# Rotary partners of q and k: swapped between neighbour partitions by DMA instead of projected a second time

### What does this kernel compute?

```python
def rotate_half(x):
    x1, x2 = jnp.split(x, 2, axis=-1)
    return jnp.concatenate([-x2, x1], axis=-1)
...
    q = q * cos * scale + rotate_half(q) * sin * scale
    k = k * cos / scale + rotate_half(k) * sin / scale
...
    h = shift_token(x)
    qkv = h @ wqkv
    q, k, v = jnp.split(qkv, 3, axis=-1)
...
    q = l2norm(q) * qs
    k = l2norm(k) * ksc
    q, k = rotary_xpos(q, k)
    o = local_attention(q, k, v)
    x = x + o @ wo
...
    h = a * jax.nn.gelu(g, approximate=False)
    x = x + h @ w2 + b2
```

### Which lines change?

The weights of q and k are laid out on the host so that the two rotary partners of a head are neighbour rows, `wqr` and `wkr` fall away, and each unit is projected once, by three matmuls, into one of two banks used in turn. VectorE multiplies this bank by both tables; the sine product `rot_b` is then copied into `rot_c` by two DMAs inside SBUF, odd rows to even ones and even to odd, and GpSimd adds `rot_a` and `rot_c`. The buffers form a ring of three. The orders of the engines are rewritten; some copies of values, transposed probabilities and head outputs go from VectorE to ScalarE, and in the first layer two low parts of the next layer's weights go from GpSimd to VectorE. The packed weight tile that is split into high and low parts becomes 2602 columns wide instead of 3626.

```diff
@@ -56,9 +56,10 @@
 HID = 341
 HB = [128, 128, 85]
 QK_SCALE = 8.0
-VALUES_BY = {"act": [2], "dve": [1, 0, 3]}
-TURNED_BY = {"act": [(0, 1), (1, 1), (3, 0)], "dve": [(0, 0), (1, 0), (2, 0), (2, 1), (3, 1)]}
-HEADS_BY = {"act": [1], "dve": [0, 2, 3, 4]}
...
@@ -85,9 +86,9 @@
                       ("conv_w", HALF * (PAD + 1)), ("conv_b", HALF), ("dt_b", HALF), ("A_log", HALF * DS), ("D", HALF), ("ln_w", 1),
                       ("ln_b", 1)])
 CELL_PACK = offsets([("w_in", P), ("w_a", P), ("w_b", P), ("w_v", P), ("w_out", P), ("b_a", 1), ("b_b", 1), ("b_v", 1)])
-FFN_PACK = offsets([("wq", 512), ("wqr", 512), ("wk", 512), ("wkr", 512), ("wv", 512), ("w1", 2 * HID),
+FFN_PACK = offsets([("wq", 512), ("wk", 512), ("wv", 512), ("w1", 2 * HID),
                     ("w2", 3 * P), ("wo", 512), ("b1", 6), ("ln_g", 1), ("ln_b", 1), ("b2", 1),
-                    ("qs", 1), ("qsr", 1), ("ks", 1), ("ksr", 1), ("w2_tail", 2 * P)])
+                    ("qs", 1), ("ks", 1), ("w2_tail", 2 * P)])
 
 FFN_CUT = FFN_PACK["w2"][1]
 RAW = max(FFN_CUT, 4096)
@@ -1513,7 +1514,7 @@
 
         hTh, hTl = sb("hTh", [P, WIN + T], F32R), sb("hTl", [P, WIN + T], F32R)
         sq = sb("sq_", [P, 2, T])
-        rot_a, rot_b = sb("rot_a", [P, 2, T]), sb("rot_b", [P, 2, T])
+        rot_a, rot_b, rot_c = (sb(name, [P, ROT_RING, T]) for name in ("rot_a", "rot_b", "rot_c"))
         qf = sb("qf", [P, PAIRS, T])
         kn = sb("kn", [P, PAIRS, T])
         kf = sb("kf", [P, PAIRS, 2 * (NT + 1) * WIN])
...
@@ -1600,6 +1603,10 @@
 
             return 2 * p + (0 if isk else 1)
 
+        def swap_done(engine, u):
+
+            engine.wait_ge(swapped[u % ROT_RING].sem, swapped[u % ROT_RING].at(2 * (u // ROT_RING + 1)))
+
         def score_bank(p, a):
 
             return a if p < LAST else PROJ + a
@@ -1644,32 +1651,51 @@
             def _(sp):
                 if split is not None:
                     split.load_next(sp)
-                for j in range(NT):
+                def swap(p, isk):
+
+                    u = unit(p, isk)
+                    slot, done = u % ROT_RING, swapped[u % ROT_RING]
+                    sp.wait_ge(rotp.sem, rotp.at(u + 1))
+                    if u >= ROT_RING:
+                        sp.wait_ge(rotb.sem, rotb.at(u + 1 - ROT_RING))
+                    sp.dma_start(rot_c[0:P:2, slot, :], rot_b[1:P:2, slot, :]).then_inc(done.sem, 16)
+                    sp.dma_start(rot_c[1:P:2, slot, :], rot_b[0:P:2, slot, :]).then_inc(done.sem, 16)
+
+                def fill(j):
+
                     values_copied(sp, j)
                     sp.dma_start(V[0:WIN, 2 * j, :], V[0:WIN, 2 * j + 1, :]).then_inc(vfill.sem, 16)
                     if j + 1 < NT:
                         sp.dma_start(V[WIN:P, 2 * j + 2, :], V[WIN:P, 2 * j + 1, :]).then_inc(vfill.sem, 16)
 
+                swap(0, 1)
+                swap(0, 0)
+                fill(0)
+                swap(1, 1)
+                swap(1, 0)
+                swap(2, 1)
+                fill(1)
+                swap(2, 0)
+                fill(2)
+                swap(3, 1)
+                fill(3)
+                swap(3, 0)
+
             @block.tensor
             def _(pe):
                 def project(p, isk):
 
 
                     u = unit(p, isk)
-                    if u:
-                        pe.wait_ge(rota.sem, rota.at(u))
-                    c, names = slice(p * P, (p + 1) * P), ("wk", "wkr") if isk else ("wq", "wqr")
-                    for r, name in enumerate(names):
-                        h, l = both(name)
-                        pe.matmul(ps[:, PROJ + r, :], lhsT=h[:, c], rhs=hTh[:, WIN:], start=True, stop=False)
-                        pe.matmul(ps[:, PROJ + r, :], lhsT=l[:, c], rhs=hTh[:, WIN:], start=False, stop=False)
+                    if u >= 2:
+                        pe.wait_ge(rota.sem, rota.at(u - 1))
+                    (h, l), c, out = both("wk" if isk else "wq"), slice(p * P, (p + 1) * P), ps[:, PROJ + u % 2, :]
+                    pe.matmul(out, lhsT=h[:, c], rhs=hTh[:, WIN:], start=True, stop=False)
+                    pe.matmul(out, lhsT=l[:, c], rhs=hTh[:, WIN:], start=False, stop=False)
                     if u == 0:
                         pe.wait_ge(shift_low.sem, shift_low.at(1))
                         pe.wait_ge(shift_low_b.sem, shift_low_b.at(1))
-                    for r, name in enumerate(names):
-                        last = pe.matmul(ps[:, PROJ + r, :], lhsT=both(name)[0][:, c], rhs=hTl[:, WIN:], start=False,
-                                         stop=True)
-                    last.then_inc(proj.sem, 1)
+                    pe.matmul(out, lhsT=h[:, c], rhs=hTl[:, WIN:], start=False, stop=True).then_inc(proj.sem, 1)
 
                 def k_norm(p):
 
@@ -1836,31 +1862,31 @@
                 pe.wait_ge(shifted_b.sem, shifted_b.at(1))
                 project(0, 1)
                 values(0)
+                project(0, 0)
                 k_norm(0)
-                project(0, 0)
+                project(1, 1)
                 values(1)
                 q_norm(0)
-                project(1, 1)
-                values(2)
+                project(1, 0)
                 k_norm(1)
-                project(1, 0)
-                scores(0)
                 project(2, 1)
                 q_norm(1)
+                scores(0)
+                project(2, 0)
+                k_norm(2)
+                values(2)
+                q_norm(2)
+                project(3, 1)
+                scores(1)
+                project(3, 0)
                 values(3)
-                k_norm(2)
-                project(2, 0)
-                scores(1)
-                project(3, 1)
-                q_norm(2)
+                k_norm(3)
                 turn(0, 0)
-                k_norm(3)
                 turn(0, 1)
-                project(3, 0)
+                q_norm(3)
                 scores(2)
+                turn(1, 0)
                 weigh(0)
-                turn(1, 0)
-                q_norm(3)
                 turn(1, 1)
                 scores(3)
                 weigh(1)
...
@@ -1912,7 +1938,7 @@
                     if p:
                         read = knorm if isk else qnorm
                         act.wait_ge(read.sem, read.at(p))
-                    act.activation(sq[:, 1 - isk, :], ps[:, PROJ, :], ACT.Square).then_inc(squared.sem, 1)
+                    act.activation(sq[:, 1 - isk, :], ps[:, PROJ + unit(p, isk) % 2, :], ACT.Square).then_inc(squared.sem, 1)
 
                 def copy_values(j):
 
...
@@ -2068,7 +2098,8 @@
 
                     u = unit(p, isk)
                     pool.wait_ge(rota.sem, rota.at(u + 1))
-                    a, b = rot_a[:, u % 2, :], rot_b[:, u % 2, :]
+                    swap_done(pool, u)
+                    a, b = rot_a[:, u % ROT_RING, :], rot_c[:, u % ROT_RING, :]
                     if isk:
                         pool.tensor_tensor(blocks(p)[:, :, 0:NT, :], tokens(a), tokens(b), ALU.add).then_inc(rotb.sem, 1)
                     else:
@@ -2080,11 +2111,6 @@
                     pool.wait_ge(rotb.sem, rotb.at(unit(p, 1) + 1))
                     k = blocks(p)[:, :, 0:NT, :]
                     pool.tensor_tensor(k, k, tokens(kn[:, p, :]), ALU.mult).then_inc(kfd.sem, 1)
-
-                def next_low(k):
-
-                    if split_next:
-                        split.next_low(pool, (k,))
 
                 def half_sum():
 
@@ -2122,10 +2148,8 @@
                 rotate(2, 0)
                 keys(2)
                 rotate(3, 1)
+                keys(3)
                 rotate(3, 0)
-                keys(3)
-                next_low(0)
-                next_low(1)
                 half_sum()
                 low_part(0)
                 low_part(1)
@@ -2140,25 +2164,26 @@
                     u = unit(p, isk)
                     if first and p == 0:
 
-                        for k, name in list(enumerate(("qs", "qsr", "ks", "ksr")))[2 * isk:2 * isk + 2]:
+                        for k, name in list(enumerate(("qs", "qs", "ks", "ks")))[2 * isk:2 * isk + 2]:
                             if isk:
                                 dve.wait_ge(pr.tables_in[layer], 16)
                                 dve.wait_ge(pr.vec_in, 32)
                             dve.tensor_scalar(rot[:, k, :], rot[:, k, :], part(name), None,
                                               ALU.mult).then_inc(rot_scaled.sem, 1)
                         dve.wait_ge(rot_scaled.sem, rot_scaled.at(2 if isk else 4))
-                    dve.wait_ge(proj.sem, proj.at(u + 1))
-                    if u >= 2:
-                        dve.wait_ge(rotb.sem, rotb.at(u - 1))
-                    dve.tensor_tensor(rot_b[:, u % 2, :], ps[:, PROJ + 1, :], rot[:, 2 * isk + 1, :], ALU.mult)
+                    dve.wait_ge(squared.sem, squared.at(u + 1))
+                    if u >= ROT_RING:
+                        swap_done(dve, u - ROT_RING)
```

(119 more changed lines are left out.)

### What did one profiled run look like?

How to read it: one execution, slowest core, us unless ns; L and a number is a source line. 1 busy time by engine, 2 the same in 40 slices (tenths; PEclk the granted TensorE clock), 3 DMA queues, 4 the chain that set the end, 5 groups by cost and what they waited for, 6 DMA issues and landing times. The chain is left out here.

```text
span 645.5 us, 10104 instructions; the slowest of 8 cores (642.4 to 645.5 us)
## 1 busy us (share of the span) xinstructions
PE 596.7 (92%) x3272; PEld 385.0 (60%) x3272; DVE 516.2 (80%) x818; ACT 425.0 (66%) x1031; POOL 379.6 (59%) x349
## 2 busy tenths in 40 slices
PE   7899999999899989889999998989999889999997
PEld 4667778533333333457777865666666646766675
DVE  2998898689986999579988878877897447866885
ACT  5758777587627865376678853867386655864775
POOL 1779999269933998056999966423551115305513
PEclk9999999999999999989999999979999999999999
DMA  7950000100000000110000006200110002000200
GB/s 201 322 183 2 1 2 0 46 0 1 1 0 0 2 0 0 43 74 1 2 2 1 1 20 240 47 1 2 29 30 3 20 1 58 2 2 2 58 3 16
DMA packets 6404, 22.78 MB, mean 35 GB/s; under 512 B 1488, under 2 KB 2000, under 8 KB 4944
## 3 DMA queue, kind: packets, MB, share of 16 engines
q1 hardware_dynamic: 6208, 22.07, 11.4%
q10 hardware_dynamic: 144, 0.07, 0.0%
HBM read 18.20 MB, written 0.26 MB: 29 GB/s over the span
## 5 line engine op out<-in xcount | busy, mean ns | idle before, releaser
L663 POOL TENSOR_TENSOR hlm<-hm,hhm 128x512 fp32r<-128x512 f32 x88 | 120.7, 1375 | 9.1 <-ACT hhm L572 8.5
L462 PE MATMUL banks<-xhm,wghm 128*128 128x512 f32 x184 | 75.3, 409 | 6.7 <-DVE gum L316 3.5
L561 ACT ACTIVATE sgm<-banks 128x512 f32<-128x512 f32 x92 | 54.9, 597 | 39.0 <-PE banks L466 38.5
L1159 POOL TENSOR_TENSOR dBu_mamba<-dtu_mamba,Bs_mamba 128x1024 f32<-128x1024 f32 x30 | 70.2, 2359 | 6.6 <-ACT Bs_mamba L996 3.3
L466 PE MATMUL banks<-xlm,wghm 128*128 128x512 f32 x184 | 73.5, 400 | 0.0
L463 PE MATMUL banks<-xhm,wglm 128*128 128x512 f32 x184 | 73.1, 397 | 0.0
L316 DVE TENSOR_TENSOR gum<-banks,sgm 128x512 f32<-128x512 f32 x88 | 60.1, 685 | 15.8 <-ACT sgm L561 15.1
L1203 DVE TENSOR_TENSOR_SCAN hs_mamba<-banks,dBu_mamba 128x1024 f32<-128x1024 f32 x32 | 72.2, 2277 | 0.2
L324 DVE TENSOR_TENSOR hm<-banks,gum 128x512 f32<-128x512 f32 x88 | 59.2, 680 | 6.5 <-POOL hlm L663 4.9
L901 PE MATMUL banks<-ffn_raw,ident 128*128 128x512 f32 x128 | 62.9, 617 | 1.0 <-DVE ffn_raw L1217 1.0
L572 ACT ACTIVATE hhm<-hm 128x512 fp32r<-128x512 f32 x88 | 55.2, 627 | 11.9 <-DVE hm L324 11.5
(11 more groups left out here) (272 smaller groups left out, 1458.0 us busy)
## 6 DMA issues: line engine op xcount, KB each, us to landing
expert_raw<-in_experts SPq DMA_DIRECT2D x7, 1152.0 KB, 14.6
ffn_raw<-in_ffn SPq DMA_DIRECT2D x2, 1813.0 KB, 7.9
Vf<-Vf SPq DMA_DIRECT2D x28, 128.0 KB, 2.3
rot<-in_consts SPq DMA_DIRECT2D x2, 1024.0 KB, 7.1
mamba_w<-in_mamba SPq DMA_DIRECT2D x2, 696.0 KB, 14.1
ffn_vec<-in_ffn SPq DMA_DIRECT2D x2, 390.5 KB, 22.9
expert_raw<-in_experts SPq DMA_DIRECT2D x2, 192.0 KB, 5.8
expert_raw<-in_experts SPq DMA_DIRECT2D x1, 384.0 KB, 6.5
```

The source lines that it names most:

```text
L462: pe.matmul(ps[:, bank, :], lhsT=wgh[:, s, at:at + P], rhs=xh[:, :], start=True, stop=False)
L561: act.activation(sg[:, q % 2, :], ps[:, 2 + q % 2, :], ACT.Silu).then_inc(silu.sem, 1)
L663: pool.tensor_tensor(hl[:, j % RING, :], h[:, j % HRING, :], hh[:, j % RING, :].bitcast(F32), ALU.subtract).then_inc(low.sem, 1)
L1159: pool.tensor_tensor(dBu[:, slot, :, :], dtu[:, :, :], Bs[:, slot, :].unsqueeze(1).to_broadcast([P, HALF, T]), ALU.mult).then_inc(driven.s ...
```

### How long did it take before?

| | |
|---|---|
| Time, median of 3 | 647.93 us (647.36 to 647.95) |
| Profiled execution: time, and span of the slowest core | 647.38 us, 645.5 us |
| TensorE busy over the span | 596.7 us (92%) |
| VectorE, ScalarE, GpSimd busy | 516.2 us (80%), 425.0 us (66%), 379.6 us (59%) |
| The four attention layers, about | 389 to 451, 451 to 511, 527 to 586, 586 to 645 us |
| One VectorE 128x512 operation reading a bank (value copy) | 0.68 us |
| One GpSimd 128x512 addition, q or k | 1.28 us |

### What was predicted before the run?

TensorE was taken to set the pace, then VectorE and the softmax hand-offs. Gains of 10.5 us in the last three layers and 0.5 in the first made 11 us, giving 637 us, range 630 to 644.

### What happened to the run time?

Run time stayed within half a per cent, down by 0.21%.

The changed kernel takes 646.15 us (median of 19 runs) against 647.69 us before (median of 19). The ratio is 0.9979, with a 95% interval of 0.9970 to 0.9989: about 1.4 us faster (the medians differ by 1.5 us), where 10.9 us had been forecast. One execution before and two after lie 17 to 33 us higher, with one half of the chip at a lower clock, and the ratio leaves them out.

A forecast was written before the change was run, and what follows sets the result against it.

The forecast's parts named there:

- TensorE sets the pace, so 5.5 us of matmuls per layer are worth much: Second attention layer, first 29 us: TensorE busy 27.25 us; 24 fewer matmuls remove 5.5 us per layer, 22 over four.
- VectorE stands close behind, four copies go to ScalarE, 3.5 us per layer remain: After TensorE's cut, VectorE (4.4 us idle) and hand-offs to the softmax limit; gain 3.5 us per layer, 10.5 for last three.
- The swap takes about 3 us and is hidden once the pipeline is full; shorter projections make up for it at the start: Way to a finished k or q: two back-to-back copies, about 3 us, hidden by three buffers with units every 2.5 us.
- In the first layer the swaps stand behind the weight load, so it gains only 0.5 us: First layer: swaps queue behind next layer's weights, about 5.7 us, holding back the first keys; gain about 0.5 us.
- The way to slower: TensorE waits more and its clock falls: Each layer: TensorE waits longer for VectorE and swaps, its clock falls; 5 us lost per layer, 650 us; slower 0.08.

### Why was the prediction wrong?

The prediction said 637 us, by 3.5 us for each of the last three attention layers and 0.5 for the first. The kernel took 646.15 us, 1.5 us less than before. The direction was right, partly by luck: 0.9 us of it comes from the first layer starting earlier, with the narrower weight tile, which the prediction had not counted. The size was not right: the layers changed by +0.6, +1.2, -1.4 and -0.8 us.

**The main cause.** After the first score products a ring of buffer reuse through TensorE, VectorE and ScalarE sets the pace, so leaving out the second projection gives far less than its matmuls take; and the swaps, together with the orders that were rewritten to hide them, take most of that back. Four measured times lay it out:

| | no swap | with the swaps |
|---|---|---|
| orders of before | 638.25 us (second projection just left out) | 655.96 us |
| new orders | 644.32 us | 646.15 us (the change) |

Leaving out the second projection alone gained 9.3 us (647.55 to 638.25). The swaps in those same orders then cost 17.7 us. The new orders recover 9.8 of them, since they project ahead and so hide most of a swap, but they are themselves 6.1 us worse where there is no swap to hide. What is left is about 1.5 us. (The kernel with the second projection just left out also keeps the old ring of two, its banks and the wide weight tile, so the table gives sizes, not exact terms.)

**Step by step.**

- *TensorE sets the pace, so 5.5 us of matmuls per layer are worth much.* Wrong from the first score products on. There the pace is that of a ring: scores, row maximum, bias, eight exponentials, next scores, as each pair writes the banks that the exponentials of the last one read. In the third layer it took 6.9 us in the changed kernel, where TensorE waited for its last exponential, against 7.5 us before. TensorE was busy for 94% of the stretch before and looked like the limit, but only about 0.6 us per pair hung on its projections. Two runs fit this: 22 us of dummy matmuls put back into the changed kernel cost only 5.2 us, and shortening the row maximum from 1.23 to 0.69 us gained 4.7 us. Ahead of the first scores TensorE's work does count in part: with the dummies they came 2.1 us later in the last two layers.
- *VectorE stands close behind, four copies go to ScalarE, 3.5 us per layer remain.* This is the term of the sum that failed: the last three layers changed by +1.2, -1.4 and -0.8 us. With the second projection left out and nothing else, layers 2 to 4 gained only 1.3, 1.8 and 1.8 us, so at most about half of the term was ever there. The total of 9.3 us came near the 11 by luck: 5.5 us lay in the first layer, where a TensorE wait of 2.5 us and the half clock behind it vanished. And the new orders, with the copies on ScalarE, had a price that the prediction put at nothing: between the second and the third pair's score products lie 8.0 us in every layer, where the old orders have 7.5 in layers 2 to 4 with the second projection and 7.0 without it. Without any swap the new orders still have 7.8 to 8.3 us there, and the old orders have 6.9 to 7.0 in layers 2 to 4 with the swaps, so this loss is that of the orders. In this interval VectorE did become the limit, as the prediction had it: it was busy for 7.87 of 7.99 us in the third layer, and another unit's product stood ahead of the row maximum. Lists and copies were changed together and not separated.
- *The swap takes about 3 us and is hidden once the pipeline is full; shorter projections make up for it at the start.* The duration was right: 2.75 us from the end of the sine product to the start of GpSimd's addition. "Hidden" failed in the orders of before: there it held up the first pair of the first layer and the last pair of each layer (its score products come 7.4 to 8.3 us after the third pair's instead of 5.3). In the new orders it is hidden in layers 3 and 4, where leaving it out moved the layers by 0.1 and 0.4 us, but the price of hiding had not been counted, as I took the rewriting of the orders for free.
- *In the first layer the swaps stand behind the weight load, so it gains only 0.5 us.* The mechanism was right and the size was not: the layer lost 0.6 us. The load, put at about 5.7 us, landed after 7.5; the swap was 8.2 us on its way, and the first scores came at 15.66 us instead of 12.14. With the load moved behind the swaps they came at 13.38, and the kernel took 642.74 us. This place on the queue alone is worth up to 3.4 us. The Trainium skill, page "DMA: Bandwidth & Descriptors", section "Queues, rings and completion order", says that on each SDMA engine descriptors are consumed in ring order; the trace agrees, with 7.7 us to landing behind the load against a median of 2.0.
- *The way to slower: TensorE waits more and its clock falls.* The clock did fall, from about 0.995 to 0.980 on the mean of the cores: to its half level (1.2 of 2.4 GHz) for some 10 us of the first layer, and in the other layers too, where it is 0.66 to 0.75 on the mean of the cores 16 to 20 us behind the first scores, where the kernel before has 1.00. In the first layer it isn't what held the first scores: with dummy matmuls the clock of its first 20 us rose from 0.74 to 0.91 up to 0.91 to 1.00, and the layer took 59.84 us for 59.94. What the lower clock costs in the other layers no run separates.

The first two layers are where the change loses against the run without the second projection: 6.1 and 2.5 us, against 0.4 and 1.0 in the last two. They are also those in which VectorE scales the rotary tables first, four more operations ahead of the first keys; no run tested whether that is the reason.

**What stays open.** Why the new orders without any swap need 14.0 and 12.6 us to the first scores of layers 1 and 2, when the old orders need 11.7 and 11.6. They put one projection and one norm product more, and one value product less, ahead of these scores, and in the 4 us ahead of them the clock is 0.65 and 0.82 on the mean of the cores where the old orders keep 1.00; which of the two leads isn't shown. Moving the delayed key norm forward alone did not change the time (646.46 us), so it is not that one instruction. Whether the load behind the swaps together with other orders would come near 638 us was not tried.

### What carries over to other kernels?

An engine that is 94% busy need not be the limit: follow one ring of buffer reuse through all engines (here 6.9 us of a 7.5 us period). While that ring lasts, the difference is all that less work on the busy engine can bring. A copy through a DMA queue that replaces work of an engine has to be priced where nothing hides it: at the first item, at the last item, and behind whatever large transfer stands on the same queue. And price a rewritten order by itself, by running the new order without the new data path and the new path in the old order: here the swaps cost 17.7 us in the old orders and 1.8 in the new ones, which cost 6.1 us themselves.

### What did the runs show of the hardware?

- A pair of SBUF-to-SBUF swaps, each 128 KB with a partition stride of two, took 2.0 us at the median from issue to landing, no more than the plain block copies (2.3 us); from the operand's end to the consumer's start the pair took 2.7 us. Behind a 1.3 MB load on the same queue it was 8.2 us.
- Less work for TensorE didn't lower its clock by itself: with 96 matmuls left out in the old orders the mean clock was 0.998, higher than before (about 0.995). With the same number of matmuls it was 0.979 in the old orders with the swaps, 0.983 in the new orders without them and 0.980 in the change, so both the waits for the swaps and the new orders go with a lower clock. The Trainium skill, page "TensorE: Matmul & The Clock Gate", section "HAM oscillation — how this bites in real kernels", tells of waits for a DMA after which the array starts cold. The first layer of the changed kernel doesn't show just this: its first score products run at half clock behind a wait of 2.65 us, but the clock had fallen some 4 us ahead of that wait, at about 399.5, behind waits of 0.62 and 1.15 us for VectorE.
